# Layer 3: the work for the next tile moved one step sooner inside the tile in front

**Profiler page.** The page is one execution under the profiler, slowest core; times in us unless marked ns, Lnnn a source line. Parts: engine busy times, 40 slices in busy tenths (PEclk is TensorE's granted clock), DMA queues, the critical chain, the costliest instruction groups (busy, mean ns, idle before and its releaser), DMA issues. The chain is left out here.

```text
span 5660.7 us, 78027 instructions
## 1 busy us (share of the span) xinstructions
PE 4327.4 (76%) x28232; PEld 1667.4 (29%) x28232; DVE 3754.2 (66%) x3299; ACT 2065.5 (36%) x1594; POOL 3062.7 (54%) x1380
## 2 busy tenths in 40 slices
PE   2779765859496896664888888889788898888870
PEld 0233321313132685441222222222222222222220
DVE  8261447565667212872888888888678888888872
ACT  0111143525253342002444444444344444444432
POOL 1000035454545113981777777777567787777770
PEclk9989987979798998786999999998889999999985
DMA  1050423232311555664878878778768888788778
GB/s 69 4 176 1 138 40 69 52 72 50 75 46 42 135 156 140 217 204 114 197 181 187 192 179 203 184 185 200 186 154 201 190 186 205 185 191 198 183 174 356
DMA packets 336522, 836.87 MB, mean 148 GB/s; under 512 B 94856, under 2 KB 127880, under 8 KB 322824
## 3 DMA queue, kind: packets, MB, share of 16 engines
q1 hardware_dynamic: 271240, 672.59, 48.0%
q10 hardware_dynamic: 48256, 92.85, 6.0%
q0 software_dynamic: 16640, 67.12, 4.2%
HBM read 658.17 MB, written 131.60 MB: 140 GB/s over the span
## 5 line engine op out<-in xcount | busy, mean ns | idle before, releaser
L1389 POOL TENSOR_TENSOR arena<-arena 128x1024 f32<-128x1024 f32 x864 | 1888.8, 2206 | 661.8 <-DMA arena<-corners 368.7
L157 PE MATMUL psum<-arena 64*64 64x512 f32 x11520 | 1308.5, 613 | 542.0 <-ACTq L815 191.6
L1688 PE MATMUL psum<-arena 64*64 64x512 f32 x9216 | 1204.5, 645 | 264.3 <-POOL arena L1389 257.8
L1565 ACT ACTIVATE arena<-arena 128x3072 f32 (+1 forms) x288 | 798.2, 2772 | 1321.2 <-PE psum L1688 1176.8
L1481 DVE COPY_PREDICATED arena<-psum,arena 128x3072 f32<-128x3072 uint8 x288 | 1065.6, 3700 | 0.0
L157 PEld LDWEIGHTS psum<-arena 64*64 64x64 f32 x11520 | 457.1, 138 | 1392.5 <-issue 1033.0
L1488 DVE COPY_PREDICATED arena<-psum,arena 128x2048 f32<-128x2048 uint8 x288 | 723.5, 2512 | 69.4 <-issue 48.2
L1688 PEld LDWEIGHTS psum<-arena 64*64 64x64 f32 x9216 | 326.9, 140 | 1096.6 <-issue 1095.6
L1662 PE MATMUL psum<-arena 128*109 (+1 forms) x1152 | 572.5, 629 | 91.2 <-ACT arena L1637 84.4
L1669 PE MATMUL psum<-arena 36*128 36x512 f32 x1152 | 605.8, 648 | 41.1 <-POOLq L1379 25.1
L1521 DVE TENSOR_TENSOR arena<-arena,psum 128x1024 f32<-128x1024 f32 x288 | 351.5, 1221 | 37.4 <-PE psum L1669 4.5
(11 more groups left out here) (147 smaller groups left out, 4160.7 us busy)
## 6 DMA issues: line engine op xcount, KB each, us to landing
arena<-corners SPq DMA_DIRECT2D x3456, 128.0 KB, 5.0
arena<-x SPq DMA_DIRECT2D x48, 1024.0 KB, 15.8
x<-arena ACTq DMA_DIRECT2D x128, 256.0 KB, 4.2
hartley<-arena POOLq DMA_DIRECT2D x64, 512.0 KB, 4.5
arena<-hartley SPq DMA_DIRECT2D x32, 1024.0 KB, 7.6
arena<-arena ACTq DMA_DIRECT2D x192, 144.0 KB
arena<-in_x SPq DMA_DIRECT2D x8, 2048.0 KB, 8.9
arena<-in_x SPq DMA_DIRECT2D x32, 512.0 KB, 4.1
```

The source lines that it names most:

```text
L157: last = nc.tensor.matmul(out(i, j), weights(i, j, t), source(i, j, t // 3, t % 3), start=(t == 0), stop=(t == K - 1), tile_position=(i * ...
L1389: nc.gpsimd.tensor_tensor(d[:, q], d[:, q], tap[:, m], ALU.mult).then_inc(prod, 1)
L1565: nc.scalar.activation(Dv[:, s, XYP:UP + 1, :, 0:W], shifted(1, ((PW, 3), (PW, RO), (1, W))), ACT.Identity)
L1688: last = nc.tensor.matmul(mixed[e * HP:(e + 1) * HP, p], wd[rows, k], Dv[rows, k % 3, q, e * (RO // 2):(e + 1) * (RO // 2), 0:W], start=st ...
```

**Old kernel.**

| | before |
|---|---|
| median of 3 runs | 5647.7 us |
| profiled execution: its own time / its span | 5662.68 us / 5660.7 us |
| TensorE busy / VectorE / GpSimd / ScalarE, share of the span | 76% / 66% / 54% / 36% |
| layer 3's product on GpSimd (L1389, 864 of them) | 1888.8 us busy, 2206 ns each, 661.8 us idle before them, 368.7 of it ended by DMA arena<-corners |
| fan-out DMAs on SyncE's queue | 3456 of 128.0 KB, 5.0 us median from issue to landing |
| granted TensorE clock, mean of the profiled execution | 0.878 |

**Task.**

```python
off_out = conv2d(x, w_off, b_off)                     # 27 channels
o1, o2, m = split(off_out, 3, axis=1)
dy, dx = ...; mask = sigmoid(m)                       # one dy, dx and mask for each tap and pixel
py, px = base_y + ky + dy, base_x + kx + dx
sampled = bilinear_gather(x, py, px) * mask           # four corners, weighted
out = einsum("bckhw,ock->bohw", sampled, weight) + bias
y = relu(batch_norm(out) * gamma + beta)
```

**Modification.** Within the tile in front, the pieces of the offset convolution, the eviction and dealing, the shapes, their products on GpSimd and the writing to DRAM each go one step sooner; `gather_reach` stays at k = 5. TensorE now does three of the four pieces of the second half in the tile before, and the last one at k = 0. No operation is added or taken away.

```diff
 # GpSimd, tile()
+                    if more and k == 4:
+                        blend(n + 1)
                     if more and k == 5:
-                        blend(n + 1)
+                        share(n + 1)
                     if more and k == 6:
-                        share(n + 1)
-                    if more and k == 7:
                         corners(n + 1, 1 - par)
 # ScalarE, tile()
-                    if more and k == 2:
+                    if more and k == 1:
                         gather(n + 1)
-                    if more and k == 4:
+                    if more and k == 3:
                         shape(n + 1)
                     if more and k == 5:
                         gather_reach(n + 1)
+                    if more and k == 6:
+                        bank(n + 1, 1 - par)
                     if more and k == 7:
-                        bank(n + 1, 1 - par)
-                    if more and k == 8:
                         bank_last(n + 1, 1 - par)
 # TensorE, tile()
-                    if more and k < 2:
-                        convolve(1, t + 1, k + 2)
-                    if more2 and k > 2:
-                        if k == 3:
+                    if more and k == 0:
+                        convolve(1, t + 1, len(PIECES) - 1)
+                    if more2 and k > 1:
+                        if k == 2:
                             pe.wait_ge(nexted, n + 2)
                             settle(pe)
-                        convolve((k - 3) // 4, t + 2, (k - 3) % 4)
+                        convolve((k - 2) // 4, t + 2, (k - 2) % 4)
 # TensorE, ahead of the first tile of a group
-                for piece in range(2):
+                for piece in range(len(PIECES) - 1):
                     convolve(1, 1, piece)
```

**After the run.** Run time went down by 2.3%.

| | before | after |
|---|---|---|
| median | 5645.39 us (4 runs beside it) | 5514.35 us (4 runs, 5510.85 to 5525.14) |
| ratio | | 0.9766, 95% interval 0.9748 to 0.9783 |
| profiled execution: time / span | 5662.68 / 5660.7 us | 5525.14 / 5523.1 us |
| granted TensorE clock | 0.878 | 0.890 |

The kernel is 2.3% faster, 131 us. All of it comes from layer 3's tiles: from one tile's output eviction on ScalarE (L1614) to the next, the 30 tiles that run inside a group took 86.16 us on average before and 81.50 us after, and 30 x 4.66 = 140 us, against 137.6 us between the two spans.

A forecast was written before the change was run, and what follows sets the result against it. It took SyncE's in-order queue, standing for the weights' write to DRAM at a layer 3 tile's start, as the bound; 5 us a tile on about 29 tiles, 145 us, gave 5503 us, range 5430 to 5600 us.

The forecast's parts named there:

- The main cause: Layer 3, tile start: SyncE's in-order queue stands for the weights' write to DRAM, 368.5 us in 27 waits.
- 5.3 us a tile for the queue: Step 1's fan-out, `keep` and the fan-outs of steps 2 and 3 come 5.3 us sooner (4225.0 - 4219.7).
- both late products: GpSimd's products of steps 2 and 3, idle 6.87 and 7.05 us for their maps, come 5.3 us sooner.
- step 2's wait for its maps: GpSimd's stall at step 2 of a tile, 6.87 us, goes to some 1.5 us.
- step 3's would mostly stay: GpSimd's 7.05 us stall at step 3 mostly stays: its fan-out still follows `keep`, a fan-out and the store.
- The rival, ScalarE held by `gather`: `gather` at k = 1 waits for `keep`, then holds ScalarE's queue 7.41 us: about 5735 us; chance of slower 0.08.
- The reason given for dismissing it: `gather`'s wait on ScalarE is hidden, since that step's pick still waits for the late product of step 2.

The follow-up runs named there:

- only the front half sooner: Kernel before with only convolution, `gather` and `shape` one step sooner, GpSimd's products and both writes as before: 5637.23 us, ratio 0.9966.

**Why the prediction was right, and where a step of it missed.**

**The main cause holds, and it was measured.** The gain comes from the last weights of the next tile being written to DRAM one step sooner, which lets SyncE's queue, working in order, go on. With only the last write and the GpSimd product ahead of it one step sooner the kernel took 5552.9 us against 5647.5, 94 of the 132 us of the whole change; with everything sooner but the two writes it took 5613.2 us, and with only the front half sooner 5637.2 against 5654.4 us. The queue's wait for the write over layer 3 fell from 475.3 to 220.4 us with the change. The front half has a part of its own, some 19 us, whose way the runs do not show. TensorE's granted clock also rose, from 0.878 to 0.890, and its busy time for the same 28232 matmuls fell from 4327.4 to 4260.3 us; how much of that reached the tile is not separated by any run here.

**The size.** The prediction took 5.3 us a tile for the queue, expected both late products (of steps 2 and 3) to come as much sooner, and counted 5 us on 29 tiles, 145 us, 5503 us in all. Measured are 4.66 us a tile on 30 tiles and 5514.35 us. The 5.3 us came from one tile, with step 1's fan-out put at 4225.0 and the first product of step 8 ending at 4219.7; the trace has 4225.94 and 4220.00, 5.9 us. In the mean over the 30 tiles, counted from the start of step 8's products, the fan-out of step 1 came 5.4 us sooner, `keep` 4.7 and the fan-out of step 2 4.5 us. So the queue did nearly what was said; the products did not follow it so simply.

**The step that missed: what would remain.** The prediction said that step 2's wait for its maps would shrink to some 1.5 us and that step 3's would mostly stay. Step 2's went from 148.9 to 35.4 us over the 32 tiles, 1.1 us a tile, much as said. Step 3's did not stay: it went from 182.0 to 43.1 us. All waits for maps together lost 276 us, where the forecast counted on 145. The prediction also did not name VectorE as the next limit: GpSimd's idle time ended by its picks rose from 260.7 to 389.1 us, and gave 128 us back.

The mean tile shows both misses. From the start of step 0's products to that of step 4's it is 5.3 us shorter (39.7 to 34.4). From step 4 to step 8 it is 3.1 us shorter (36.9 to 33.9), which was not forecast: VectorE's first pick of step 5, which waits for codes that TensorE makes behind step 3's sum, stood 143.6 us before and 6.0 us after. From step 8 to the next step 0 it is 3.7 us longer (9.6 to 13.3), mostly because step 0 waits longer for VectorE (GpSimd idle 2.6 us ahead of it before, 5.6 after). The two misses nearly cancelled, so it is partly luck that the sum came so near. A stall that ends on one releaser does not tell how far behind it the next one stands.

**What held VectorE.** Its waits behind the branch to the near tile's code rose from 48.2 to 90.3 us. With the branch taken out and the far tile's code left out, the changed kernel went from 5514 to 5439 us and the waits vanished, while the kernel before did not move (ratio 1.0004): there the same waits were hidden behind the late maps. So the change uncovered a cost of some 80 us that had been free. The long waits are the fetching of code from beyond the branch: the instruction queue carries 246 packets with the branch and 132 without it, and in the changed kernel each of the twelve longest waits holds two of these packets and ends 1.7 to 2.1 us after the second. The Trainium skill, "Runtime: NRT & Kernel Launch", section Instruction fetch mechanics, says that a taken branch to code outside the two pages at hand must fetch it by DMA before the engine goes on. The removed waits, up to 8.0 us each, and the packets inside them agree with that. In the kernel before, the first such packet started within 0.6 us of the wait's start in the same twelve tiles; after, it started 0.8 to 4.2 us into the wait, and what followed took 3.4 to 4.5 us in both. So it is the late start that made the waits longer; why the fetch started later is not shown.

**The rival, ScalarE held by `gather`.** The prediction feared 3 us a tile more than the queue wins, 5735 us. In the changed kernel `gather` waited for `keep` 15.2 us in all, in 7 of 32 tiles, since `keep` came sooner with the write. With the front half alone moved, where `keep` was still late, it waited 118.1 us and the kernel was still 0.3% faster (5637.2 against 5654.4 us), and none of VectorE's first picks has its wait ended by ScalarE's pixels: those waits end on TensorE's codes (279.9 us in 112 waits). The reason given for dismissing it, that the pick waits anyway, stood.

**What to carry to other kernels.**

When a queue issues in order, look at its own waits, not only at the engines': one late semaphore at the head delays everything in line, and the engine that pays may show its stall steps later. Move the thing that the queue stands for, then expect the tile to fall only as far as the next limit: ask, for the freed stall, which other releaser was nearly as late. A wait that costs nothing today (here the fetch of code behind a branch) becomes real once the stall in front of it is gone; taking it out of the kernel before and of the kernel after tells the two apart.

**What the runs showed of the hardware that was not expected.**

- Issuing alone fills most of the queue's line: the 12 fan-outs of a step hold SyncE's queue 5.4 us at least and 6.0 us in the median, and the 12 DMAs of `keep` 9 us, while one fan-out lands 3.8 us (5.0 before the change; medians) after its issue. As an estimate from these, nine steps at 5.4 us and `keep` make 58 us of a tile of 81.5. The Trainium skill, "DMA: Bandwidth & Descriptors", section Issuing engines are not separate DMA queues, says that the time to start a DMA is usually small beside the DMA itself. For one fan-out the trace agrees, 0.42 us to issue against 3.8 us to land; the 12 of a step in line take longer to issue than one of them needs to land.
- VectorE's branch made it wait up to 8.0 us in one tile, while two 8 KB packets of code were fetched. Taking it out was worth nothing in the kernel before (ratio 1.0004) and took the kernel after from 5514 to 5439 us.
- TensorE's clock still falls in single stretches. The kernel after, three stretches (after the busy times of the engines come the granted clock, the DMA share and GB/s):

```profile
4141.00:4148.00 7.00, 4.64 (x35) 1.34 (x33) 5.47 (x2) 3.03 (x3) 3.27 (x2) 1.00 1.03 226
4150.00:4161.00 11.00, 11.00 (x39) 2.96 (x38) 8.13 (x5) 0.43 (x1) 9.69 (x6) 0.56 0.53 126
4161.00:4168.00 7.00, 7.00 (x32) 2.53 (x34) 6.25 (x3) 4.72 (x3) 1.37 (x2) 1.00 0.98 263
```

The granted clock was 1.00 (2.4 GHz), then 0.56 (nearly the lower level, 1.2 GHz), then 1.00 again; ahead of the fall TensorE had worked 4.64 of 7 us, with a wait of 2.46 us for VectorE. One step's sum over the channels, 32 matmuls at L1688, took 5.99 us in the slow stretch and 3.66 us in the step before and the one after it. Over the whole execution the clock rose from 0.878 to 0.890 as stalls went.
